# A third residual batch ahead of the expert stage, kept in its PSUM bank

### What is the reference?

```python
x = layernorm(x + attention(x))
attn_out = layer_norm(x, attn_nw, attn_nb)
combine, dispatch = top1_gate(attn_out, wg, capacity)      # capacity = 1024 rows
dispatched = einsum('sec,sm->ecm', dispatch, attn_out)
h = gelu(einsum('ecm,emi->eci', dispatched, inter_w) + inter_b[:, None, :])
expert_out = einsum('eci,eim->ecm', h, output_w) + output_b[:, None, :]
moe_out = einsum('sec,ecm->sm', combine, expert_out)
rh = gelu(attn_out @ res_inter_w + res_inter_b)            # 128 -> 512
res_mlp_out = rh @ res_output_w + res_output_b             # 512 -> 128
coef = softmax(attn_out @ res_coef)
out = res_mlp_out * coef[:, :1] + moe_out * coef[:, 1:] + x
out = layernorm(out)
```

### What was edited?

A third batch (number 2) goes through `res_up`, `res_gelu` and `res_down` at the end of the attention stage. It uses buffer 0 of `xH`, `xL` and `h2`, and its result stays in bank 6 until `first` reads it in the residual stage; only batches 0 and 1 are copied to `r_early`. The expert stage, which turned its tiles in bank 6, turns them in bank 7. What ran beside the last expert tile for batch 2 now runs there for batch 3, and the residual stage begins with batch 4 on TensorE.

```diff
-        EARLY = 2
+        EARLY = 3
+        KEPT = 2
@@ res_down
-                if not isinstance(b, int) or b >= 4 + EARLY:
+                if not isinstance(b, int) or b >= 4 + KEPT:
                     pe.wait_ge(y1_ready, J * (b - 3))
@@ attention, tensor, after the schedule
                 res_up(pe, 1, 1, IC - 1)
                 for c in range(IC):
                     res_down(pe, 1, 1, 1, c)
+                for c in range(IC):
+                    res_up(pe, 2, 0, c)
+                for c in range(IC):
+                    res_down(pe, 2, 0, 2, c)
@@ attention, scalar
                     if isinstance(i, int) and NB - 1 <= i < NB - 1 + EARLY:
                         act.wait_ge(xnT_ready, i - (NB - 1) + 1)
-                        res_high(act, i - (NB - 1), i - (NB - 1))
+                        res_high(act, i - (NB - 1), (i - (NB - 1)) % 2)
...
                 res_keep(act, 1)
+                for c in range(IC):
+                    res_gelu(act, 2, 0, c)
@@ attention, vector
-                        res_low(ve, i - (NB - 1), i - (NB - 1))
+                        res_low(ve, i - (NB - 1), (i - (NB - 1)) % 2)
@@ experts, tensor and scalar
-                        mm = pe.transpose(psum[6][:, j * P:(j + 1) * P], s_in[:, t % RING, j, 0:D], ident)
+                        mm = pe.transpose(psum[7][:, j * P:(j + 1) * P], s_in[:, t % RING, j, 0:D], ident)
...
-                pe.wait_ge(r_kept, EARLY)
+                pe.wait_ge(r_kept, KEPT)
...
-                    act.activation(s_f[:], psum[6][:], ACT.Identity, bias=ln_b, scale=ln_w).then_inc(sT_ready, 1)
+                    act.activation(s_f[:], psum[7][:], ACT.Identity, bias=ln_b, scale=ln_w).then_inc(sT_ready, 1)
@@ residual, scalar and vector
-                    weigh(b, b)
+                    weigh(b, b % 2)
...
-                    if b < EARLY:
+                    if b < KEPT:
                         r = r_early[:, b]
                         ve.wait_ge(r_kept, b + 1)
                     else:
                         r = psum[4 + k]
                         ve.wait_ge(out2_done, b + 1)
```

### What does the profiler show before the change?

How to read it: one execution, slowest core, us unless ns; L and a number is a source line. 1 busy time by engine, 2 the same in 40 slices (tenths; PEclk the granted TensorE clock), 3 DMA queues, 4 the chain that set the end, 5 groups by cost and what they waited for, 6 DMA issues and landing times. The chain is left out here.

```text
span 445.7 us, 8153 instructions
## 1 busy us (share of the span) xinstructions
PE 408.9 (92%) x2365; PEld 326.0 (73%) x2365; DVE 323.3 (73%) x1141; ACT 302.2 (68%) x614; POOL 291.8 (65%) x300
## 2 busy tenths in 40 slices
PE   4799999999999999988939999999999999999960
PEld 3567767777777777757728888888877999999950
DVE  4646777777788887755329999999983489876760
ACT  2457877788777777758528788878767666666620
POOL 3414578888777777776510567666766299998764
PEclk9799999999999999999969999999999999999995
DMA  5725134444111110400033223322210314333111
GB/s 184 250 97 209 48 107 136 152 154 144 53 61 54 53 32 31 123 7 5 9 87 98 88 85 115 114 65 82 66 42 24 111 61 137 96 124 101 43 43 47
DMA packets 26514, 39.42 MB, mean 88 GB/s; under 512 B 4656, under 2 KB 9905, under 8 KB 26470
## 3 DMA queue, kind: packets, MB, share of 16 engines
q1 hardware_dynamic: 21412, 34.35, 24.1%
q0 software_dynamic: 4096, 4.08, 3.1%
q10 hardware_dynamic: 962, 0.47, 0.4%
HBM read 22.10 MB, written 21.23 MB: 97 GB/s over the span
## 5 line engine op out<-in xcount | busy, mean ns | idle before, releaser
L997 POOL DMA_INDIRECT moe_dram<-e_out,s_in x64 | 66.9, 1046 | 57.2 <-ACT e_out L946 41.0
L212 POOL DMA_INDIRECT slots_dram<-rows,slot_all x64 | 63.4, 991 | 39.3 <-DVE slot_all L639 24.3
L177 PEld LDWEIGHTS bank<-res_out,h 128*128 128x128 f32 x480 | 62.1, 191 | 6.1 <-ACT h L163 1.3
L177 PE MATMUL bank<-res_out,h 128*128 128x128 f32 x480 | 63.2, 276 | 0.3
L163 ACT ACTIVATE h<-bank,vecs 128x512 f32<-128x512 f32 x64 | 43.2, 683 | 29.1 <-PE bank L158 28.9
L1144 POOL TENSOR_SCALAR res<-y,mean,rs 128x128 f32<-128x128 f32 x64 | 56.6, 895 | 2.7 <-issue 2.3
L372 PE MATMUL bank<-probT,x_in 128*128 128x512 f32 x128 | 57.6, 593 | 0.8 <-issue 0.8
L500 ACT ACTIVATE prob<-bank,nmax 128x512 f32<-128x512 f32 x64 | 43.8, 687 | 19.0 <-DVE nmax L600 19.0
L935 ACT ACTIVATE h<-bank,vecs 128x512 f32<-128x512 f32 x64 | 44.0, 688 | 15.9 <-PE bank L886 11.4
L600 DVE TENSOR_REDUCE nmax<-bank 128x1 f32<-128x512 f32 x64 | 43.8, 691 | 8.0 <-PE bank L363 8.0
L1038 DVE TENSOR_TENSOR hL<-h,hH 128x512 fp32r<-128x512 f32 x64 | 45.1, 704 | 2.2
(11 more groups left out here) (158 smaller groups left out, 1032.2 us busy)
## 6 DMA issues: line engine op xcount, KB each, us to landing
slots_dram<-empty_t SPq DMA_DIRECT2D x4, 1056.0 KB, 6.5
s_in<-slots_dram SPq DMA_DIRECT2D x16, 264.0 KB, 2.7
xt_in<-x_T SPq DMA_DIRECT2D x16, 256.0 KB, 3.0
x_in<-x_tok SPq DMA_DIRECT2D x16, 256.0 KB, 2.7
moe_dram<-zero_t SPq DMA_DIRECT2D x4, 1024.0 KB, 5.3
moe<-moe_dram SPq DMA_DIRECT2D x16, 256.0 KB, 2.9
out<-res SPq DMA_DIRECT2D x16, 256.0 KB, 2.0
wi_in<-inter_w SPq DMA_DIRECT2D x8, 256.0 KB, 3.1
```

What stands on the lines that cost most here:

```text
L177: mm = pe.matmul(R, h2[:, u, c, j * P:(j + 1) * P], res_out[:, c], start=False, stop=(c == IC - 1), skip_group_check=True)
L212: po.indirect_dma_start(out=slots_dram, out_offset=bass.IndirectOffsetOnAxis(ap=slot_all[:, b, j:j + 1], axis=0), in_=rows[:, b, j], in_of ...
L997: po.indirect_dma_start(out=moe_dram, out_offset=bass.IndirectOffsetOnAxis(ap=s_in[:, t % RING, j, D:D + 1].bitcast(U32), axis=0), in_=e_o ...
```

### How fast was the old version?

| what | value |
|---|---|
| time, median of 3 runs | 445.54 us (445.09 to 445.82) |
| the profiled execution | 447.51 us |
| its span in the trace | 445.7 us |
| busy: PE / DVE / ACT / POOL | 408.9 / 323.3 / 302.2 / 291.8 us |
| POOL, L1144, one of `norm`'s four operations | 895 ns mean, x64 |
| POOL, L1137, `factor` | 1069 ns mean, x16 |
| ACT, L163, one `res_gelu` | 683 ns mean, x64 |

### Did it help?

New time over old: 0.984, so faster.

The changed kernel takes 438.24 us (median of 4 runs, 438.07 to 438.33) against 445.59 us (445.09 to 445.82) of the kernel before: 7.35 us less, a ratio of 0.984 with a 95% interval of 0.983 to 0.986.

What follows compares the result with a forecast made beforehand. The prediction took TensorE to bound the residual stage, with GpSimd's chain ending almost together with it after the change. Its terms: 445.5 - 6.6 (batch moved) - 0.5 (clock) + 0.6 (GpSimd) = 439.0 us, range 437.4 to 441.6.

Steps and rivals of the forecast that it cites:

- one batch less in the stage that TensorE bounds: Residual stage: TensorE sets the pace at 6.60 us a batch; moving one batch into the hole takes 6.6 us off the end.
- Filling the hole: Between attention and experts: with TensorE's idle filled the clock should stay up, and the expert stage gains about 0.5 us.
- the delay: Start of the expert stage: the hole is too short for the batch, so the first turn starts near 230.7, 1.6 us later.
- What comes back: First expert tiles: at full clock twelve matmuls take 2.9 us, not 4.57, and turns 0.60, not 1.09, returning most of the delay.
- The 0.6 us taken back for GpSimd: Residual stage: GpSimd's 7.2 us slack is nearly used up, VectorE waits longer and may hold up `res_low`; 0.6 us lost.
- The way to slower: Clock falls despite the filled hole, extra batch takes 13 us, expert stage starts 7.4 us late: 446.4 us; chance of slower 0.04.

### Why was the prediction right, and what was mis-sized in it?

Forecast were 439.0 us in a range of 437.4 to 441.6; measured were 438.24 us against 445.59 before.

**The main cause is the one forecast: one batch less in the stage that TensorE bounds.** In the residual stage TensorE works without a pause at 6.6 us for a batch, and one batch fewer runs there. The stage lasted 85.07 us on TensorE before and 78.92 after, 6.15 us less, and everything behind it kept its distance: GpSimd's last operation ended 13.8 us behind the last batch's first output matmul in both kernels. Shown by runs: with the batch taken out of the stage and nearly nothing put into the hole (TensorE's idle of 5.73 us ahead of the expert stage, while the first slot tile is loaded) the kernel took 440.29 us, 5.1 below before, and 6.2 to 6.3 below it where runs of like granted clock are compared; with a useless batch put into the hole and nothing taken out of the stage, 444.28, against 438.24 with both, a step of 6.0 us. The bank for the experts' turns is only what makes this possible: in bank 7 but otherwise as before the kernel took 445.58 us against 445.41.

**Filling the hole was worth about 1.1 us, where 0.5 was forecast.** With useless matmuls in the hole and nothing else changed the kernel went from 445.41 to 444.28 us, with an interval of 0.4 to 1.9 that does not shut out 0.5. In the traces the third turn (the transposes of the third slot tile) comes 17.01 us behind batch 1's `res_down` with the batch in the hole; with an empty hole it came at 18.34 before, at 18.14 with only the bank changed, and at 17.42 in the fastest run with the batch moved and the hole left all but empty. So the worth differs between executions, from 0.4 to 1.3 us.

The part that was mis-sized is the delay. The forecast let `res_down` wait for the batch's fourth gelu, at 226.9 on the clock of the trace before, and then take 4 us, so that the first turn would come 12.3 us behind batch 1's `res_down` (230.7 - 218.44). It came at 11.47. The fourth gelu ended when forecast (225.39 in the trace after, which is 226.86 with the 1.47 us by which that trace is ahead), but `res_down` had begun 0.7 us before that (224.73), as each of its first four matmuls waits for one gelu more and not for all four, and it was followed by the turn after 3.71 us. What comes back was sized well by its total: 0.5 net and 1.6 of delay make 2.1 us, and from the first turn to the third it takes 5.54 us instead of 7.71, 2.17 less. The first tile's twelve matmuls gave 1.69 of that (2.88 us, from 231.10 to 233.98, instead of 4.57), the first turn with its copy 0.48 (1.57 instead of 2.05), and the second turn, though shorter too, nothing, since TensorE then waited 0.47 us for VectorE (`sL`).

**The clock.** Rows of the granted clock and the busy times, 223 to 230 and 230 to 240 us (columns: length, busy us of PE, PEld, DVE, ACT, POOL with their instructions, granted clock, DMA share, GB/s), before:

```profile
223.00:230.00 7.00, 1.27 (x8) 0.87 (x6) 1.29 (x2) 1.63 (x3) 1.16 (x2) 0.69 0.32 82
230.00:240.00 10.00, 9.03 (x34) 7.03 (x34) 7.35 (x14) 7.10 (x11) 0.00 (x0) 0.70 0.45 134
```

and after:

```profile
223.00:230.00 7.00, 6.05 (x45) 5.41 (x44) 1.40 (x3) 4.17 (x7) 0.00 (x0) 1.00 0.26 80
230.00:240.00 10.00, 9.53 (x46) 7.72 (x47) 8.82 (x17) 7.36 (x12) 0.00 (x0) 1.00 0.45 136
```

Before, TensorE had stood idle for 5.73 us and came back at the lower of its two levels (1.2 GHz; the other is 2.4). Its matmuls of 512 columns started 0.43 us apart until 235.8, and 0.23 us apart from 236.1 on; a mean of 0.70 over 230 to 240 is a mixture of the levels 0.5 and 1 (0.5 for 6 us and 1 for 4 give 0.70). After, the clock was 1.00 throughout, with idles of 0.96 and 0.47 us only. The Trainium skill, page "TensorE: Matmul & The Clock Gate", section "What's actually happening", says the same in general: the throttled state is the default, and activity releases it. This trace agrees.

**The 0.6 us taken back for GpSimd was nearly the right size by luck, for the wrong reason.** The prediction said that GpSimd's slack of 7.2 us would be eaten up and that VectorE, waiting for it, would hold up the splits. The trace after shows GpSimd with 5.3 us of waits left and VectorE waiting 2.0 us for it instead of 2.4. The slack was not fixed. GpSimd started its first batch 13.7 us behind the stage's first bias matmul instead of 15.6, while VectorE waited 0.8 us for the first expert rows' DMA and not 4.0; and its `norm` operations took 859 ns in the mean instead of 895, 2.3 us over 64. They took 852 to 859 ns in all three traces with the batch moved out of the stage and 892 to 897 in all three with it there. Why they got faster was not tried.

What did cost 0.46 us is ScalarE. Its timeline at the start of the residual stage, changed kernel:

```profile
337.90 3.83 ACT L1121 ACTIVATE y<-rows,coef_all 128x128 f32<-128x128 f32 x12
341.63 0.61 ACT L145 ACTIVATE xH<-kept_T 128x512 fp32r<-128x512 f32 x1
342.15 1.24 ACT L164 ACTIVATE h<-bank,vecs 128x512 f32<-128x512 f32 x2
343.29 1.27 ACT L1121 ACTIVATE y<-rows,coef_all 128x128 f32<-128x128 f32 x4
344.46 1.25 ACT L164 ACTIVATE h<-bank,vecs 128x512 f32<-128x512 f32 x2
```

and before:

```profile
340.88 2.43 ACT L1114 ACTIVATE y<-rows,coef_all 128x128 f32<-128x128 f32 x8
343.21 0.62 ACT L144 ACTIVATE xH<-kept_T 128x512 fp32r<-128x512 f32 x1
343.74 1.24 ACT L163 ACTIVATE h<-bank,vecs 128x512 f32<-128x512 f32 x2
344.87 1.27 ACT L1114 ACTIVATE y<-rows,coef_all 128x128 f32<-128x128 f32 x4
346.04 1.25 ACT L163 ACTIVATE h<-bank,vecs 128x512 f32<-128x512 f32 x2
```

With three batches computed early instead of two, the loop that scales their input rows puts twelve operations ahead of the stage's first gelus instead of eight: 3.83 us and not 2.43. Before, the fourth gelu was under way until 347.3 and the `res_down` that needs it began at 347.5, just in time. After, the fourth runs on to 345.7 while that `res_down` has begun at 344.5, and waits. With the scaling of the third batch moved behind two gelus (and one split on VectorE moved ahead) the second batch took 6.59 us again, and the kernel 437.83 instead of 438.24 us.

**The sum of the traces.** 6.15 us from the residual stage, already less the 0.46, and 1.13 to 1.33 by the third turn make 7.3 to 7.5 us; measured were 7.35. The forecast of 6.6 + 0.5 - 0.6 = 6.5 was 0.85 short, most of it by the filled hole.

**The way to slower**, a clock that falls in spite of the filled hole, did not come about: the extra batch ran at 1.00.

### What carries over to other kernels?

Work that the bound engine must do anyway can be put where that engine waits for a DMA, even when it doesn't quite fit: here 6.6 us into an idle of 5.7 delayed the next stage by 0.8 and gave 7.35 in all, some 6.2 where the work was taken away and some 1.1 because the engine came out of the hole at full clock. When a constant counts early work, look at every loop that it bounds, on engines with slack too: one more turn of such a loop stood ahead of the first gelus and cost half a microsecond on TensorE. Slack of a neighbouring engine that is read from the trace before is no fixed budget: here the engine started 1.9 us earlier in its stage and its operations became shorter, so that 5.3 of 7.2 us were left and not none.

### What did the runs show of the hardware that was not expected?

- Useless matmuls in a DMA wait made the kernel faster by themselves (444.28 against 445.41 us), though by their trace they delayed the next stage's start by 0.7 us.
- Time is lost to the low clock ahead of the hole too, in some executions only. Three of 19 runs of the kernel before (447.34 to 447.44), one of ten with the turns in bank 7 (447.32), two of four with the batch moved and the hole empty (441.09, 441.20) and one of ten with useless matmuls in it (446.07) lie 1.3 to 1.6 us above the next lower run of their kernel. Their mean granted clock is 0.967 or 0.968 with an empty hole, where the others have 0.972 to 0.979, and 0.977 with a filled one, where the others have 0.981 to 0.988. One such execution was profiled, that of the kernel before (447.51, 0.968): its clock was 0.68 from 16 to 20 us and 0.50 from 20 to 24, where the profile with the turns in bank 7 (445.83) has 1.00, and batch 1's `res_down` began at 218.44 and not at 217.05. That the other long ones lost their time there too is likely by their clocks, but not shown.
- Without these runs the time still varies less with the hole filled: 444.44 to 446.00 before (16 runs), 445.07 to 445.88 with the turns in bank 7 (9) and 438.65 to 439.50 with the batch moved (2), against 0.3 us each in the changed kernel (4), in that with the scaling moved too (4) and in nine of the ten with useless matmuls (444.18 to 444.44). The traces show why this may be: with an empty hole the third turn came at 18.34, 18.14 and 17.42 us behind batch 1's `res_down` in the three executions profiled, with a filled one at 16.84, 16.98 and 17.01. More executions of one kernel were not profiled, so it isn't shown.
- Start to start, a matmul of 512 columns took 0.427 us at the low clock and 0.227 to 0.232 at the high. The Trainium skill, "TensorE: Matmul & The Clock Gate", section "Wait — 56ns, not 53.3ns?", has 426.7 and 215.7 ns. The trace agrees at the low level; at the high one it shows 11 to 16 ns more, with the fp32r operands of this kernel, and the measurement decides. Whether the type of the operands makes the difference was not tried.
